# First attention layer: one values product moved a tile ahead, and the two output parts put side by side

## The chip, the cores and the metric

The kernel runs on one core of a Trainium2 chip. The metric is the device time of one execution, in microseconds (us), so lower is better. The engines are named as the profile names them: PE is TensorE (PEld its weight loads), DVE is VectorE, ACT is ScalarE, POOL is GpSimd, SP is SyncE.

## What is computed

Two transformer layers over 64 sequences of 64 tokens with 128 features (4096 tokens in all). Each layer is a cross attention and a feed-forward part, each behind a layer norm and added back to `x`. Only the first attention matters for this change:

```
qh = heads(layernorm(x) @ Wq.T);  kh = heads(ctx @ Wk.T);  vh = heads(ctx @ Wv.T)    # 16 heads of 64
scores = qh @ kh.T + mask                                                            # 64 x 64 per head
probs  = softmax(scores)
x = x + concat_heads(probs @ vh) @ Wo.T
```

After it come a feed-forward part with int8 activations and ternary weights (its scale is a quantile over all activations, so that everything before it must have ended), a second attention with 16 heads of 8, and a feed-forward part with 8 experts, of which each token uses two.

## The kernel before

The 4096 tokens are 32 tiles of 128 tokens, two sequences in each. Before the loop the weights are folded: `wa` (split_a in the profile) holds Wq and Wk multiplied together per head, `wc` (split_cd) holds Wv and Wo multiplied together per head. So a tile needs four products on PE, in the function `step0` of the TensorE block:

- `keys(t, k, q)`, L1486 to L1488: a quarter of the keys of a tile, six matmuls into PSUM bank `u_ps`. That is one bank for all quarters, so each quarter waits until ACT has copied the quarter before it to SBUF (`u_copy`, L636, semaphore `u_ready`).
- `scores(t, q)`, L1500: four matmuls into two banks. It waits for the key copies of both tiles of its pair.
- `values(t, r, s)`, L1517 to L1519: half `s` of the values of a tile (8 of the 16 heads), two banks with three matmuls each. After the second bank it raises `v_psum`. The two banks serve both halves, so a half waits until the half before it is copied out, one part by ACT (`v_copy`, L643) and one by DVE (`v_copy`, L948).
- `outputs(t, r, part)`, L1541: the probabilities times the values, in two parts of eight matmuls.

Between these stand two kinds of transposes: `xT` (L1464) of the next tile's normalised tokens, whose bank is `u_ps` as well and which waits for the last key copy, and `probsT` (L1528) of the probabilities of the tile before, which waits for POOL.

The softmax of a tile goes through three engines: DVE adds the mask (L998) and takes the maximum (L1002), POOL subtracts it (L480), ACT takes the exponential (L674), DVE sums (L1023) and inverts (L1025), POOL multiplies (L483). Then `probsT` of that tile may run, in the next step.

Each engine has a `step0` (POOL: `rows0`) of its own, written out by hand, and does its instructions in the written order; the steps meet only at semaphores. The helper `tiles` calls them for tiles 0 to 7, in a loop, and for the last tiles.

The products `keys` and `values` have float32r operands; `scores`, `outputs` and both transposes have float32 operands.

Of the kernel before, what the change touches and what calls it, by code (L numbers as in the profile page):

```python
# [28 lines left out]
W = GRP * P  # L29
# [85 lines left out]
def build(nc, a, out):  # L115
# [10 lines left out]
    def sem(name):  # L126
        if name not in sems:
            sems[name] = ctx.enter_context(nc.semaphore(name))
        return sems[name]
# [12 lines left out]
    with ctx:  # L142
# [63 lines left out]
        wc, wd = w13h[:, 0:EXP * FF], w13h[:, EXP * FF:2 * EXP * FF]  # L206
# [18 lines left out]
        ch_ring = sb("ch_ring", [P, 4, P], f32r)  # L225
        cl_ring = sb("cl_ring", [P, 4, P], f32r)
# [63 lines left out]
        ps = ctx.enter_context(nc.psum_tensor("ps", [P, 8, 512], fp32))  # L290
# [16 lines left out]
        def tiles(eng, body, last):  # L307

            for t in range(8):
                body(t, t % 4)  # L310
            with eng.Fori(2, TILES // 4 - 1) as j:
                for q in range(4):
                    body(4 * j + q, q)
            for t in range(TILES - 4, last):
                body(t, t % 4)
# [29 lines left out]
        def has(t, d=0):  # L345

            return not isinstance(t, int) or 0 <= t + d < TILES
# [265 lines left out]
        def _(act):  # L613
# [18 lines left out]
            def u_copy(t, k, q):  # L632

                act.wait_ge(sem("u_psum"), 4 * t + k + 1)
                h = HALF * (q % 2) + 2 * k
                nc.scalar.copy(u_sb[:, q // 2, h:h + 2, :].rearrange("p h k -> p (h k)"), u_bank(t, k)).then_inc(sem("u_ready"), 1)  # L636

            def v_copy(t, r, s, b):

                act.wait_ge(sem("v_psum"), 2 * t + s + 1)  # L640
                if s == 0 and has(t, -2):
                    act.wait_ge(sem("pv_done"), t - 1)
                nc.scalar.copy(vp[64 * s:64 * s + 64, r, b, :], v_ps[64 * b:64 * b + 64, :]).then_inc(sem("v_act"), 1)  # L643
# [8 lines left out]
            def step0(t, q):  # L652
                r = q % 2
                if isinstance(t, int) and t == TILES:
                    weight_sums()
                if has(t):
                    v_copy(t, r, 0, 0)
                if has(t, 1):
                    xT_copy(t + 1)
                if has(t, -1):  # L660

                    act.wait_ge(sem("pT_psum"), t)
                    if has(t, -2):
                        act.wait_ge(sem("pv_done"), t - 1)
                    nc.scalar.copy(pT[:, :, :].rearrange("p c n -> p (c n)"), pT_ps).then_inc(sem("pT_ready"), 1)  # L665
                if has(t, 2):
                    u_copy(t + 2, 0, (q + 2) % 4)
                if has(t):
                    v_copy(t, r, 1, 0)
                if has(t, 2):  # L670
                    u_copy(t + 2, 1, (q + 2) % 4)
                if has(t):
                    act.wait_ge(sem("shifted"), t + 1)
                    nc.scalar.activation(sm[:, r, :], sm[:, r, :], ACT.Exp).then_inc(sem("exped"), 1)  # L674
                if has(t, 2):
                    u_copy(t + 2, 2, (q + 2) % 4)
                    u_copy(t + 2, 3, (q + 2) % 4)

            xT_copy(0)
# [5 lines left out]

            act.wait_ge(sem("ctx_split"), GROUPS // 2)
            act.wait_ge(sem("ctx_split2"), GROUPS // 2)
            tiles(act, step0, TILES + 1)

            nc.scalar.copy(ident16[:, :], ident[:, :]).then_inc(sem("ident16_set"), 1)  # L690
# [170 lines left out]
        def _(dve):  # L861
# [121 lines left out]
            def step0(t, q):  # L983
                r = q % 2
                s3 = sm[:, r, :].rearrange("p (h k) -> p h k", k=S)

                waiting = isinstance(t, int) and t == TILES + 1
                if has(t, -2) and not waiting:
                    add0(t - 2, r)
                if has(t):  # L990
                    v_copy(t, r, 0, 1)

                    dve.wait_ge(sem("s_psum"), t + 1)
                    dve.wait_ge(sem("mask_r%d" % r), (t // 2 + 1) * 16 if isinstance(t, int) else t * 8 + 16 - 8 * r)
                    if has(t, -2):
                        dve.wait_ge(sem("pT_psum"), t - 1)
                    for s in range(2):
                        ins = nc.vector.tensor_tensor(by_slot(sm, r, s), ps[:, s, :].rearrange("p (c k) -> p c k", k=S),  # L998
                                                      absb[:, r, 0:S].unsqueeze(1).to_broadcast([P, HALF, S]), ALU.add)
                    ins.then_inc(sem("masked"), 1)  # L1000
                    dve.wait_ge(sem("masked"), t + 1)
                    nc.vector.tensor_reduce(smx[:, r, :], s3, AX.X, ALU.max).then_inc(sem("maxed"), 1)  # L1002
                    v_copy(t, r, 1, 1)
                if has(t, 2):

                    dve.wait_ge(sem("xnT_psum"), t + 1)
                    if isinstance(t, int) and t + 2 == GRP:
                        dve.wait_ge(sem("rstd_ready"), 2)
                    normalise(xn[:, r, :], t + 2, "xn_ready")
                if has(t, -3):  # L1010
                    rows0(t - 3, 1 - r)
                if has(t, -4) and not (isinstance(t, int) and t == TILES + 2):
                    largest0(t - 4)
                if isinstance(t, int) and t == TILES - 4:
                    dve.wait_ge(sem("cand0"), SAMPLE // 8)
                    sample(cand[:, 0:SAMPLE])
                if waiting:
                    ternary_weights()
                    largest0(t - 3)
                    add0(t - 2, r)  # L1020
                if has(t):
                    dve.wait_ge(sem("exped"), t + 1)
                    nc.vector.tensor_reduce(ssum[:, r, :], s3, AX.X, ALU.add).then_inc(sem("summed"), 1)  # L1023
                    dve.wait_ge(sem("summed"), t + 1)
                    nc.vector.reciprocal(sinv[:, r, :], ssum[:, r, :]).then_inc(sem("inverted"), 1)  # L1025


            for g in range(GROUPS // 2, GROUPS):
                dve.wait_ge(sem("ctx_high"), g + 1)
                cols = slice(W * g, W * g + W)  # L1030
                nc.vector.tensor_tensor(ctxl[:, cols], ctxT[:, cols], ctxh[:, cols].bitcast(fp32), ALU.subtract).then_inc(sem("ctx_split2"), 1)
            dve.wait_ge(sem("ctx_split"), GROUPS // 2)
            tiles(dve, step0, TILES + 4)

            dve.wait_ge(sem("cand0"), TILES)
# [408 lines left out]
        def _(pe):  # L1444
# [56 lines left out]
                                 u_sb[:, q // 2, HALF * s:HALF * s + HALF, k:k + 64], start=True, stop=True)  # L1501
                ins.then_inc(sem("s_psum"), 1)

            def values(t, r, s):

                pe.wait_ge(sem("ring_ready"), t + 1)
                pe.wait_ge(sem("ring_high"), t + 1)
                if s == 0 and not has(t, -1):

                    pe.wait_ge(sem("u_ready"), 2 * 4)  # L1510
                if s == 1 or has(t, -1):
                    pe.wait_ge(sem("v_act"), 2 * t + s)
                    pe.wait_ge(sem("v_dve"), 2 * t + s)
                for j in range(2):
                    heads = slice(W * (2 * s + j), W * (2 * s + j) + W)
                    dst = ps[:, 4 + j, :]
                    mm(dst, ch_ring[:, r, :], wc[:, heads], start=True, stop=False)  # L1517
                    mm(dst, ch_ring[:, r, :], wd[:, heads], start=False, stop=False)  # L1518
                    ins = mm(dst, cl_ring[:, r, :], wc[:, heads], start=False, stop=True)  # L1519
                ins.then_inc(sem("v_psum"), 1)  # L1520

            def probsT(t, r, phase):

# [34 lines left out]
            def step0(t, q):  # L1558
                r = q % 2
                if isinstance(t, int) and t == TILES:  # L1560
                    weight_sums()
                if has(t):
                    values(t, r, 0)
                    scores(t, q)
                if has(t, 1):
                    xT(t + 1, 1 - r)
                if has(t, -1):
                    probsT(t - 1, 1 - r, 0)
                if has(t, 2):
                    keys(t + 2, 0, (q + 2) % 4)  # L1570
                if has(t):
                    values(t, r, 1)
                if has(t, 2):
                    keys(t + 2, 1, (q + 2) % 4)
                if has(t, -1):
                    outputs(t - 1, 1 - r, 0)
                if has(t, 2):
                    keys(t + 2, 2, (q + 2) % 4)
                if has(t, -1):
                    outputs(t - 1, 1 - r, 1)  # L1580
                if has(t, 2):
                    keys(t + 2, 3, (q + 2) % 4)

            xT(0, 0)
            for t in range(2):
                for k in range(4):
                    keys(t, k, t)
            tiles(pe, step0, TILES + 1)

            pe.wait_ge(sem("x_added"), TILES)  # L1590
# [286 lines left out]
```

## Time and profile before

| What | Value |
|---|---|
| Time, median of 3 runs | 917.12 us (914.68 to 919.01) |
| The profiled execution's own time | 916.61 us |
| Its span, first to last instruction | 914.8 us |
| Mean granted TensorE clock | 0.892 of full |
| PE busy | 755.2 us (83%) |
| DVE, ACT, POOL busy | 661.9, 497.0, 462.5 us |

The rows of a trace give the start of a group of instructions, its length, engine, line, operation, operands and count; in brackets stands the time that the engine was idle ahead of it, and what released it. Matmuls are pipelined, so what one costs is read from its start to the start of the next. The profile also cuts the span into stretches and gives for each the busy time of every engine and the TensorE clock that was granted, where 1.00 is 2.4 GHz and 0.50 is 1.2 GHz.

### The profile page before, as it was taken

The numbers are of one execution on the slowest core, as the hardware profiler recorded it, in microseconds if no ns is written. First come the engines' busy times: TensorE is split into PE (matmuls) and PEld (weight loads), VectorE is DVE, ScalarE is ACT, GpSimd is POOL, SyncE is SP. The second block draws the span as 40 slices with busy tenths as digits, with TensorE's granted clock in tenths as the row PEclk, the third lists the DMA queues.
The fourth block names the chain that finished last, engine by engine and source line by source line (L and its number), as shares of the span: only waits on it lengthen the run. The fifth ranks groups of instructions, "written<-read, shape, count | busy, mean of one in ns | idle before, by whom it ended". The sixth has DMA issues, their size and how long they took to land.

```text
span 914.8 us, 18684 instructions
## 1 busy us (share of the span) xinstructions
PE 755.2 (83%) x5895; PEld 562.0 (61%) x5895; DVE 661.9 (72%) x1677; ACT 497.0 (54%) x946; POOL 462.5 (51%) x526
## 2 busy tenths in 40 slices
PE   5699999999999999943577457999989778999980
PEld 5567777777777777631234344666767556777760
DVE  2867777777777777877698696888996836655572
ACT  2555555555555555420783586888775535444430
POOL 0434455554445554530000128997597584777771
PEclk9999999999999999975787656999995759999995
DMA  9722222322222210020000201000000032332355
GB/s 232 163 63 63 64 65 64 81 71 65 62 62 62 62 33 4 2 93 0 1 1 1 93 0 47 2 1 2 8 25 25 28 88 56 94 91 78 89 159 161
DMA packets 77303, 53.98 MB, mean 59 GB/s; under 512 B 10508, under 2 KB 73231, under 8 KB 76848
## 3 DMA queue, kind: packets, MB, share of 16 engines
q1 hardware_dynamic: 72624, 44.54, 19.4%
q0 software_dynamic: 4608, 8.54, 2.8%
q8 instruction: 39, 0.64, 0.3%
q14 instruction: 32, 0.26, 0.1%
HBM read 23.50 MB, written 30.59 MB: 59 GB/s over the span
## 4 chain that ended last, share of the span: by engine, by line
PE 63%; DVE 15%; ACT 9%; issue 7%; DMA 3%; POOL 2%; SPq 0%; DVEq 0%; ACTq 0%; POOLq 0%
PE ps L1541 6%; PE ps L1500 6%; PE ps L1528 6%; PE ps L1486 5%; PE ps L1487 3%; PE ps L1813 3%; PE ps L1488 3%; PE ps L1517 3%; PE ps L1518 3%; PE ps L1519 3%; PE ps L1790 2%; PE ps L1792 2%; PE ps L1791 2%; PE ps L1714 2%; PE ps L1454 2%
## 5 line engine op out<-in xcount | busy, mean ns | idle before, releaser
L483 POOL TENSOR_TENSOR sm<-sm,sinv 128x1024 f32<-128x1024 f32 x32 | 61.0, 1906 | 93.1 <-DVE sinv L1025 93.1
L511 POOL TENSOR_TENSOR cs<-h,hmask 128x1024 f32<-128x1024 f32 (+1 forms) x32 | 50.5, 1578 | 107.9 <-DVE col L1190 106.7
L948 DVE COPY ctxT<-ps 64x1024 f32<-64x1024 f32 x64 | 78.5, 1227 | 32.6 <-PE ps L1519 32.0
L636 ACT COPY wide<-ps 128x512 f32<-128x512 f32 x128 | 75.2, 588 | 48.9 <-PE ps L1488 44.2
L480 POOL TENSOR_TENSOR sm<-sm,smx 128x1024 f32<-128x1024 f32 x32 | 61.0, 1906 | 77.7 <-DVE smx L1002 77.7
L599 POOL DMA_INDIRECT parts<-m_raw x80 | 79.4, 993 | 30.9 <-issue 19.3
L643 ACT COPY ctxT<-ps 64x1024 f32<-64x1024 f32 x64 | 64.3, 1005 | 48.5 <-PE ps L1519 44.4
L1486 PE MATMUL ps<-x_high,split_a 128*128 (+1 forms) x256 | 82.0, 320 | 6.7 <-ACT xnT L630 5.0
L1528 PE MATMUL ps<-ident,sm 128*128 128x128 f32 x512 | 75.2, 295 | 5.0 <-POOL sm L483 2.7
L581 POOL DMA_INDIRECT rows<-wide,slot x64 | 63.9, 999 | 23.9 <-issue 17.6
L1487 PE MATMUL ps<-x_low,split_a 128*128 (+1 forms) x256 | 73.2, 286 | 0.0
L1488 PE MATMUL ps<-x_high,split_b 128*128 (+1 forms) x256 | 73.0, 285 | 0.0
L1541 PE MATMUL ps<-ctxT,pT 128*64 128x128 f32 x1024 | 71.0, 283 | 1.1 <-ACT pT L665 1.1
L1528 PEld LDWEIGHTS ps<-ident,sm 128*128 128x128 f32 x512 | 63.5, 152 | 9.0 <-ACT sm L819 5.2
L1541 PEld LDWEIGHTS ps<-ctxT,pT 128*64 128x64 f32 x1024 | 56.2, 139 | 10.0 <-ACT pT L665 2.2
L1500 PE MATMUL ps<-wide,xnT 128*64 128x512 f32 x256 | 62.0, 605 | 0.0
L1486 PEld LDWEIGHTS ps<-x_high,split_a 128*128 128x128 f32 x256 | 49.7, 194 | 19.8 <-ACT wide L636 8.3
L843 ACT ACTIVATE sm<-ps 128x512 f32<-128x512 f32 x40 | 23.9, 598 | 67.2 <-PE ps L1792 67.2
L1400 DVE TENSOR_TENSOR cl_ring<-ps,ch_ring 128x256 fp32r<-128x256 f32 x40 | 17.0, 424 | 57.7 <-ACT ch_ring L834 56.9
L998 DVE TENSOR_TENSOR sm<-ps,absb 128x512 f32<-128x512 f32 x64 | 41.2, 686 | 22.5 <-PE ps L1500 22.3
L1517 PE MATMUL ps<-split_cd,ch_ring 128*128 128x512 f32 x128 | 51.4, 402 | 0.8 <-ACT wide L636 0.8
L1269 DVE TENSOR_REDUCE smx<-ps 128x16 f32<-128x1024 f32 x32 | 39.1, 1221 | 17.6 <-PE ps L1714 17.1
(280 smaller groups left out, 2080.3 us busy)
## 6 DMA issues: line engine op xcount, KB each, us to landing
rows<-filler SPq DMA_DIRECT2D x28, 660.0 KB, 5.5
h<-rows SPq DMA_DIRECT2D x80, 66.0 KB, 1.9
cs<-parts SPq DMA_DIRECT2D x8, 512.0 KB, 4.6
ctxT<-in_ctxT SPq DMA_DIRECT2D x2, 1024.0 KB, 10.0
ctxT<-in_ctxT SPq DMA_DIRECT2D x1, 2048.0 KB, 7.7
ctxT<-in_we SPq DMA_DIRECT2D x2, 1024.0 KB, 6.6
out<-x_sb SPq DMA_DIRECT2D x8, 256.0 KB, 2.4
parts<-m_raw POOLq DMA_INDIRECT x80, 2.4
```

The source lines that it names most:

```text
L581: nc.gpsimd.indirect_dma_start(xs[:, :], bass.IndirectOffsetOnAxis(ap=slot[:, k, t:t + 1], axis=0), row[k][:, t, :], None, bounds_check=RO ...
L599: nc.gpsimd.indirect_dma_start(ybuf[:, :], bass.IndirectOffsetOnAxis(ap=at[:, D:D + 1].bitcast(i32), axis=0), at[:, 0:D], None, bounds_che ...
L636: nc.scalar.copy(u_sb[:, q // 2, h:h + 2, :].rearrange("p h k -> p (h k)"), u_bank(t, k)).then_inc(sem("u_ready"), 1)
L643: nc.scalar.copy(vp[64 * s:64 * s + 64, r, b, :], v_ps[64 * b:64 * b + 64, :]).then_inc(sem("v_act"), 1)
L948: nc.vector.tensor_copy(vp[64 * s:64 * s + 64, r, b, :], v_ps[64 * b:64 * b + 64, :]).then_inc(sem("v_dve"), 1)
L1486: mm(dst, mTh[:, h, :], ctxh[:, cols], start=True, stop=False)
L1487: mm(dst, mTh[:, h, :], ctxl[:, cols], start=False, stop=False)
L1488: ins = mm(dst, mTl[:, h, :], ctxh[:, cols], start=False, stop=True)
L1500: ins = mm(ps[64 * b:64 * b + 64, s, :], xnT[:, 64 * b:64 * b + 64], u_sb[:, q // 2, HALF * s:HALF * s + HALF, k:k + 64], start=True, stop ...
L1517: mm(dst, ch_ring[:, r, :], wc[:, heads], start=True, stop=False)
L1528: ins = nc.tensor.transpose(pT_ps[:, P * c:P * c + P], sm[:, r, P * c:P * c + P], ident[:, :])
L1541: ins = mm(o_ps[64 * b:64 * b + 64, 0:D], pT[:, c, 64 * b:64 * b + 64], vp[:, r, b, D * c:D * c + D], start=(c == 0), stop=(c == HALF - 1))
```

## The change

On PE, a step runs `scores`, `xT`, `probsT`, then a quarter of the keys, the first bank of the second half of values, a quarter of the keys, the second bank, a quarter of the keys, both output parts in a row, then the first bank of the next tile's first half of values, the last quarter of the keys, and the second bank. ACT and DVE copy the first half of the next tile's values at the end of a step, where they copied the tile's own at its start. ACT takes the third key copy ahead of the exponential. The first tile's first half stands ahead of the loop on all three engines. No arithmetic is added or removed.

```
 # ScalarE
-                if has(t):
-                    v_copy(t, r, 0, 0)
...
+                if has(t, 2):
+                    u_copy(t + 2, 2, (q + 2) % 4)
                 if has(t):
                     act.wait_ge(sem("shifted"), t + 1)
                     nc.scalar.activation(sm[:, r, :], sm[:, r, :], ACT.Exp).then_inc(sem("exped"), 1)
+                if has(t, 1):
+                    v_copy(t + 1, 1 - r, 0, 0)
                 if has(t, 2):
-                    u_copy(t + 2, 2, (q + 2) % 4)
                     u_copy(t + 2, 3, (q + 2) % 4)
 # VectorE
                 if has(t):
-                    v_copy(t, r, 0, 1)
...
+                if has(t, 1):
+                    v_copy(t + 1, 1 - r, 0, 1)
                 if has(t):
                     dve.wait_ge(sem("exped"), t + 1)
                     nc.vector.tensor_reduce(ssum[:, r, :], s3, AX.X, ALU.add).then_inc(sem("summed"), 1)
 # TensorE
-            def values(t, r, s):
+            def values(t, r, s, j):
...
                 if s == 1 or has(t, -1):
-                    pe.wait_ge(sem("v_act"), 2 * t + s)
-                    pe.wait_ge(sem("v_dve"), 2 * t + s)
-                for j in range(2):
...
+                    if j == 0:
+                        pe.wait_ge(sem("v_act"), 2 * t + s)
+                        pe.wait_ge(sem("v_dve"), 2 * t + s)
...
+                if j == 1:
+                    ins.then_inc(sem("v_psum"), 1)
...
                 if has(t):
-                    values(t, r, 0)
                     scores(t, q)
...
                 if has(t):
-                    values(t, r, 1)
+                    values(t, r, 1, 0)
                 if has(t, 2):
                     keys(t + 2, 1, (q + 2) % 4)
-                if has(t, -1):
-                    outputs(t - 1, 1 - r, 0)
+                if has(t):
+                    values(t, r, 1, 1)
                 if has(t, 2):
                     keys(t + 2, 2, (q + 2) % 4)
                 if has(t, -1):
+                    outputs(t - 1, 1 - r, 0)
                     outputs(t - 1, 1 - r, 1)
+                if has(t, 1):
+                    values(t + 1, 1 - r, 0, 0)
                 if has(t, 2):
                     keys(t + 2, 3, (q + 2) % 4)
+                if has(t, 1):
+                    values(t + 1, 1 - r, 0, 1)
```

How the instructions stand, at three places of the loop over tiles. First PE, in the middle of a step: the last row of each piece is the first matmul of the third quarter of the keys, and the rows ahead of it are what PE does just before. Before the change that is the end of the second quarter of the keys and an output part:

```order
236 L1486 MATMUL ps<-x_high,split_a 128x256
237 L1487 MATMUL ps<-x_low,split_a 128x256
238 L1488 MATMUL ps<-x_high,split_b 128x256
239 L1541 MATMUL ps<-ctxT,pT 64x128 x8
240 L1486 MATMUL ps<-x_high,split_a 128x256
```

In the changed kernel it is the second bank of the values' second half (keys are now L1490 to L1492, values L1521 to L1523):

```order
232 L1492 MATMUL ps<-x_high,split_b 128x256
233 L1521 MATMUL ps<-split_cd,ch_ring 128x512
234 L1522 MATMUL ps<-split_cd,ch_ring 128x512
235 L1523 MATMUL ps<-split_cd,cl_ring 128x512
236 L1490 MATMUL ps<-x_high,split_a 128x256
```

The values' second half ended ahead of the second quarter of the keys and now ends right ahead of the third; the output part has gone from between.

Second, ACT, one step, from the transposed tokens' copy (xnT) on; wide is a key copy, ctxT a copy of values, pT the probabilities' copy, ACTIVATE the exponential. Before:

```order
56 L630 COPY xnT<-ps 128x128
57 L665 COPY pT<-ps 128x1024
58 L636 COPY wide<-ps 128x512
59 L643 COPY ctxT<-ps 64x1024
60 L636 COPY wide<-ps 128x512
61 L674 ACTIVATE sm<-sm 128x1024
62 L636 COPY wide<-ps 128x512 x2
63 L643 COPY ctxT<-ps 64x1024
```

And in the changed kernel:

```order
56 L630 COPY xnT<-ps 128x128
57 L663 COPY pT<-ps 128x1024
58 L636 COPY wide<-ps 128x512
59 L643 COPY ctxT<-ps 64x1024
60 L636 COPY wide<-ps 128x512 x2
61 L674 ACTIVATE sm<-sm 128x1024
62 L643 COPY ctxT<-ps 64x1024
63 L636 COPY wide<-ps 128x512
```

The last key copy of a step stood ahead of the next tile's values copy and now stands behind it; the copy of the second half still stands between the first and the second key copy.

Third, DVE, the end of a step. Before:

```order
122 L940 MAX absb<-absb 128x8
123 L942 COPY cs<-absb 128x8
124 L1023 TENSOR_REDUCE ssum<-sm 128x16
125 L1025 RECIPROCAL sinv<-ssum 128x16
126 L911 TENSOR_TENSOR x_sb<-x_sb,ps 128x128
```

And in the changed kernel:

```order
122 L942 MAX absb<-absb 128x8
123 L944 COPY cs<-absb 128x8
124 L950 COPY ctxT<-ps 64x1024
125 L1026 TENSOR_REDUCE ssum<-sm 128x16
126 L1028 RECIPROCAL sinv<-ssum 128x16
```

The copy of the next tile's values now stands ahead of the softmax sum of this tile.

## Rows read from the trace of the kernel before

**Rows 1.** The page, busy time by engine: us, share of the span, instructions.
```profile
PE 755.2 (83%) x5895; PEld 562.0 (61%) x5895; DVE 661.9 (72%) x1677; ACT 497.0 (54%) x946; POOL 462.5 (51%) x526
```

**Rows 2.** Stretches: length, busy us of PE, PEld, DVE, ACT, POOL, clock, DMA.
```profile
161.00:184.00 23.00, 23.00 (x179) 17.20 (x176) 17.73 (x36) 13.82 (x20) 11.35 (x14) 1.00 0.32 78
```

**Rows 3.** Timeline of PE, one step: start, us, engine, line, operation, count.
```profile
154.28 1.94 PE L1500 MATMUL ps<-wide,xnT 128*64 128x512 f32 x8
...
156.32 1.04 PE L1528 MATMUL ps<-ident,sm 128*128 128x128 f32 x8
157.11 0.36 PE L1486 MATMUL ps<-x_high,split_a 128*128 x1
...
157.91 0.40 PE L1517 MATMUL ps<-split_cd,ch_ring 128*128 128x512 f32 x1
...
159.29 0.28 PE L1486 MATMUL ps<-x_high,split_a 128*128 x1
...
160.09 1.09 PE L1541 MATMUL ps<-ctxT,pT 128*64 128x128 f32 x16
161.16 0.39 PE L1486 MATMUL ps<-x_high,split_a 128*128 x1
161.38 0.28 PE L1487 MATMUL ps<-x_low,split_a 128*128 x1
161.50 0.28 PE L1488 MATMUL ps<-x_high,split_b 128*128 x1
...
162.07 1.09 PE L1541 MATMUL ps<-ctxT,pT 128*64 128x128 f32 x16
163.09 0.38 PE L1486 MATMUL ps<-x_high,split_a 128*128 x1
...
165.37 1.94 PE L1500 MATMUL ps<-wide,xnT 128*64 128x512 f32 x8
```

**Rows 4.** Timeline of ACT, the same step.
```profile
158.30 0.59 ACT L636 COPY wide<-ps 128x512 f32<-128x512 f32 x1
159.49 1.01 ACT L643 COPY ctxT<-ps 64x1024 f32<-64x1024 f32 x1 [0.60 <-PE ps L1519]
160.52 0.58 ACT L636 COPY wide<-ps 128x512 f32<-128x512 f32 x1
```

**Rows 5.** Timeline of DVE and POOL, the same step.
```profile
159.49 1.23 DVE L948 COPY ctxT<-ps 64x1024 f32<-64x1024 f32 x1 [0.51 <-PE ps L1519]
...
162.23 1.21 DVE L1023 TENSOR_REDUCE ssum<-sm 128x16 f32<-128x1024 f32 x1
...
163.48 0.25 DVE L1025 RECIPROCAL sinv<-ssum 128x16 f32<-128x16 f32 x1
...
163.81 1.91 POOL L483 TENSOR_TENSOR sm<-sm,sinv 128x1024 f32<-128x1024 f32 x1 [2.84 <-DVE sinv L1025]
```

**Rows 6.** Timeline of PE and POOL in the last steps, where no keys are left.
```profile
380.49 1.97 PE L1541 MATMUL ps<-ctxT,pT 128*64 128x128 f32 x32
...
382.39 0.50 PE L1517 MATMUL ps<-split_cd,ch_ring 128*128 128x512 f32 x1
...
385.32 1.90 POOL L483 TENSOR_TENSOR sm<-sm,sinv 128x1024 f32<-128x1024 f32 x1 [2.71 <-DVE sinv L1025]
...
387.28 0.98 PE L1528 MATMUL ps<-ident,sm 128*128 128x128 f32 x7 [1.37 <-POOL sm L483]
```

**Rows 7.** Later: PE after idle times, and stretches around them (columns as above).
```profile
474.55 0.39 PE L1667 MATMUL ps<-w1q,qT 128*128 128x512 bf16 x1 [1.69 <-DVE cs L1216]
...
652.83 0.45 PE L1737 MATMUL ps<-ident,wide 128*128 128x128 f32 x1 [1.33 <-DVE x_sb L1265]
653.07 1.91 PE L1528 MATMUL ps<-ident,sm 128*128 128x128 f32 x8
...
475.00:482.00 7.00, 6.74 (x24) 5.34 (x24) 5.91 (x24) 3.57 (x7) 0.00 (x0) 0.51 0.01 4
...
652.50:656.00 3.50, 3.17 (x15) 3.06 (x15) 3.38 (x7) 1.35 (x3) 0.00 (x0) 0.52 0.00 0
```

More of the change, by code:

```diff
@@ L687, in _ @@
             act.wait_ge(sem("ctx_split2"), GROUPS // 2)
+            v_copy(0, 0, 0, 0)
             tiles(act, step0, TILES + 1)
@@ L1032, in _ @@
             dve.wait_ge(sem("ctx_split"), GROUPS // 2)
+            v_copy(0, 0, 0, 1)
             tiles(dve, step0, TILES + 4)
@@ L1511, in values @@
                 if s == 1 or has(t, -1):
-                    pe.wait_ge(sem("v_act"), 2 * t + s)
-                    pe.wait_ge(sem("v_dve"), 2 * t + s)
-                for j in range(2):
[L1515 to L1520, printed above, removed]
+                    if j == 0:
+                        pe.wait_ge(sem("v_act"), 2 * t + s)
+                        pe.wait_ge(sem("v_dve"), 2 * t + s)
+                heads = slice(W * (2 * s + j), W * (2 * s + j) + W)
+                dst = ps[:, 4 + j, :]
+                mm(dst, ch_ring[:, r, :], wc[:, heads], start=True, stop=False)
+                mm(dst, ch_ring[:, r, :], wd[:, heads], start=False, stop=False)
+                ins = mm(dst, cl_ring[:, r, :], wc[:, heads], start=False, stop=True)
+                if j == 1:
+                    ins.then_inc(sem("v_psum"), 1)
             def probsT(t, r, phase):
@@ L1587, in _ @@
                     keys(t, k, t)
+            values(0, 0, 0, 0)
+            values(0, 0, 0, 1)
             tiles(pe, step0, TILES + 1)
```

## The prediction

> **What bounds the kernel now.** I read the page's busy times first: PE is the busiest engine, 755.2 of 914.8 us [rows 1]. That is a mean over stages, so I cut the first attention into stretches of 23 us. From 69 to 368 us all thirteen of them have PE busy 23.00 of 23.00 us at clock 1.00; one stands for them [rows 2]. There PE is the bound: a step takes 165.37 − 154.28 = 11.09 us [rows 3], and the timeline of PE in it shows no idle time. So two things count: PE work that goes away, and new idle time of PE. The order lists in the section on the change show what moves; the timelines of ACT, DVE and POOL say how long each hand-over takes.
>
> The reader should see one detail in rows 3 and 4. The second half of the values ends where the keys go on, at 159.29. ACT starts to copy it at 159.49 (1.01 us), then copies a key quarter (160.52, 0.58 us, to 161.10), and at 161.16 PE starts the third quarter of the keys, which needs that copy. PE fills these 1.87 us with a key quarter and an output part, and has nothing to spare.
>
> **What the change removes.** All matmuls stay. The scores and the transposes already stood side by side; what merges is the two output parts. Apart they take 161.16 − 160.09 = 1.07 and 163.09 − 162.07 = 1.02 us [rows 3], together 382.39 − 380.49 = 1.90 us [rows 6], which is 0.19 less. One passage from float32r to float32 and one back go as well. The first keys matmul behind an output part takes 0.22 us to the next start, the second 0.12 [rows 3], so a passage costs 0.10; I take as much for the way in. Saved: 0.19 + 0.20 = 0.39 us a step, on PE's path.
>
> **What it adds.** Three waits on PE, each worked out from the same hand-overs, which the edit leaves as they are.
>
> First, the third key quarter. Its key copy still stands on ACT behind the copy of the values' second half, but that half now ends right ahead of it: no work of PE lies between. The 1.87 us from 159.29 to 161.16 become idle: 1.87 us a step.
>
> Second, the second key quarter needs the first key copy, which ends at 158.30 + 0.59 = 158.89; with the same 0.06 us of hand-over PE could start at 158.95. Between the first and second quarter now stands one bank of values, not two: half of 159.29 − 157.91, or 0.69 us, so PE arrives at 157.91 + 0.69 = 158.60 and waits 0.35 us.
>
> Third, the transposes of the probabilities. DVE now copies the next tile's values ahead of the softmax sum, and these values are PE's last work of a step. From their end the chain is: 0.20 to the start of the copy (159.29 to 159.49), 1.23 for it and 0.03 to the next instruction, 1.25 from the sum to the inverse (162.23 to 163.48), 0.33 to POOL's multiply (163.81) [rows 3, 5], 1.96 from there to the transposes (385.32 to 387.28, where PE waited for just this) [rows 6]. That is 5.00 us. Against it PE has the scores and the token transpose, 156.32 − 154.28 = 2.04 us [rows 3], and 0.10 for a passage. So PE waits 2.9 us. In every second step part of it comes earlier: the scores of an even tile need the last key copy, which ACT now makes behind the same values' copy, 1.87 us after the values' end. That lies inside the 2.9 us and adds nothing; in odd steps the scores cover it.
>
> Who else is behind a waiting instruction? On DVE the sum, the inverse and the addition of the output wait with the copy; the addition is wanted only by the output parts, which PE reaches after three key quarters. On ACT the exponential stands ahead of the new copy. POOL's ring copies for the next values stand behind its multiply as before and are wanted only at the step's end. No DMA is moved: SP's mask loads hang on the mask addition and follow the step. I cost these at nothing, since all of it runs beside PE's idle time.
>
> Sum of a step: 1.87 + 0.35 + 2.9 − 0.39 = 4.7 us. The keys run a tile pair ahead, so 30 of 32 steps have this form: 30 × 4.7 = 141 us. The step would be 15.8 us long.
>
> **The clock.** PE would be idle for 1.9 and 2.9 us in each step, and the trace shows what idle times do. After 1.69 us idle the granted clock fell from 1.00, and the stretch from 475 to 482 us has 0.51; after 1.33 us it fell too, and the stretch from 652.5 to 656 has 0.52; after 1.37 us the eight transposes at 387.28 still ran at full speed [rows 6, 7]. So idle times as long as the ones to come have cost the clock. The price: eight transposes take 1.91 us at the lower level [rows 7] and 1.04 at the higher [rows 3], 1.84 times as long. The shorter spell is (1 − 0.52) / 0.5 × 3.5 = 3.4 us long and costs 3.4 × (1 − 1/1.84) = 1.5 us if PE works throughout. The bounds are no spell at all, 0, and the longer kind once a step, 7 × (1 − 0.51) / 0.5 × 0.457 = 3.1 us, 94 in all. I take one short spell a step, 30 × 1.5 = 46 us, because one step has two idle times above 1.69 us, and because part of a spell is itself filled with waits that don't depend on the clock.
>
> One rule speaks against this term. The Trainium skill (TensorE: Matmul & The Clock Gate, section "Why this matters for your kernels") says that the clock stays up as long as idle gaps between bursts of matmuls stay under about 3 us; none here is longer than that, so by the rule the term would be 0. The trace differs: 1.69 us went ahead of a fall [rows 7].
>
> Forecast: the profiled execution took 916.6 us (0.5 below the median of 917.1, so no correction). 916.6 + 141 + 46 = 1104 us.
>
> **The rivals.**
> *The clock stays up.* All three waits come, but the clock stays at 1.00 through them: 916.6 + 141 = 1058 us. For it: 1.37 us did no harm, and in odd and even steps the idle time is cut differently. Against it: 1.33 and 1.69 us did harm. The skill's rule just named is this rival's.
> *The clock falls twice as far.* The long spell in each step: 916.6 + 141 + 94 = 1152 us. Against it: the spell from 652.5 us, after one idle time of 1.33 us, was half as long [rows 7].
> *Only ACT's waits count.* If DVE had the sum done before the copy, the third wait would shrink to the 1.87 us of even steps: 0.94 on average. The step gains 1.87 + 0.35 + 0.94 − 0.39 = 2.8 us, in all 83: 1000 us. Against it: DVE's list has the copy ahead of the sum.
> *Faster.* The joined output block is the whole effect: 916.6 − 30 × 0.39 = 905 us. It decides at the third key quarter: the wait there must fall below 0.39 us, so ACT would need the copies of 1.01 and 0.58 us done within that time of the values' end. The two take 1.59 us of work alone [rows 4], so I see no way to it.
>
> **How the numbers follow.** Forecast 0.62 (its own range 1075 to 1135); clock stays 0.24; long spells 0.06; only ACT's waits 0.05; faster 0.02; waits that just cancel the gain 0.01. The range 1045 to 1135 takes in the first two, with some 10 us off the waits at the low end, and leaves out the long spells and the small cases. A measurement of this kernel tells a change from none at about 0.5%, here 4.6 us. Slower by more: 0.62 + 0.24 + 0.06 + 0.05 = 0.97; faster by more 0.02; between 0.01.
>
> **What would show it.** Right, if PE in the changed kernel is idle ahead of the third key quarter for about 1.9 us, released by an ACT key copy, and ahead of the probabilities' transposes for about 2.9 us (in even steps split with the scores), released by POOL; if the output parts stand as one block of 1.9 us; if DVE's sum starts right behind its copy of values; and if stretches of the stage show a mean clock of 0.7 to 0.9. The clock term is wrong if these stretches show 1.00. The whole is wrong if PE is still busy for 23 of 23 us there, or if the sum stands ahead of the copy in the trace.

## The result and the profile after

The changed kernel takes 1085.85 us (median of 4 runs, 1078.28 to 1086.31), the kernel before 915.9 us beside it: a ratio of 1.183, with a 95% interval of 1.177 to 1.189. It is slower by 170 us. The forecast was 1104 us, with a range of 1045 to 1135. The ratios in this text leave out the executions that count as slowed, the medians hold all, and for three kernels of the experiments (e4_pe_only, e6_last_key_copy and e7_split_bank) the profiled execution is one slowed behind the first attention, so that only the attention is read from it.

The page of the changed kernel, busy time by engine, answers to [rows 1]:

```profile
PE 793.7 (73%) x5893; PEld 585.0 (54%) x5895; DVE 660.0 (61%) x1677; ACT 495.1 (46%) x946; POOL 461.0 (43%) x526
```

DVE, ACT and POOL work as long as before, within 2 us each. PE is busy 38.5 us longer, though the change adds no matmul, and its share falls to 73%: that points to both idle time and a lower clock. The stage shows whether they are there. First PE's waits from 52 to 552 us in the changed kernel (waiting engine and line, what released it, us in total, times, longest):

```profile
PE ps L1490 <- ACT wide L636: 52.7, 45, 1.7
PE ps L1533 <- POOL sm L483: 52.3, 30, 2.6
PE ps L1504 <- ACT wide L636: 24.6, 15, 1.8
```

L1490 is the first matmul of a key quarter, L1533 the transposes of the probabilities, L1504 the scores. In the kernel before, PE has no such wait in the steps from 54.4 to 376 us. Where they stand shows in the timeline of PE over two steps in which the clock stayed up (start, length, engine, line, in brackets the idle time ahead):

```profile
511.30 1.94 PE L1504 MATMUL ps<-wide,xnT 128*64 128x512 f32 x8 [1.58 <-ACT wide L636]
...
514.44 1.09 PE L1533 MATMUL ps<-ident,sm 128*128 128x128 f32 x8 [0.94 <-POOL sm L483]
...
516.55 0.39 PE L1523 MATMUL ps<-split_cd,cl_ring 128*128 128x512 f32 x1
517.12 0.39 PE L1490 MATMUL ps<-x_high,split_a 128*128 128x256 f32 x1 [0.18 <-ACT wide L636]
...
518.40 0.39 PE L1523 MATMUL ps<-split_cd,cl_ring 128*128 128x512 f32 x1
520.49 0.38 PE L1490 MATMUL ps<-x_high,split_a 128*128 128x256 f32 x1 [1.70 <-ACT wide L636]
...
525.58 1.94 PE L1504 MATMUL ps<-wide,xnT 128*64 128x512 f32 x8
...
530.37 1.09 PE L1533 MATMUL ps<-ident,sm 128*128 128x128 f32 x8 [2.59 <-POOL sm L483]
...
533.05 0.38 PE L1490 MATMUL ps<-x_high,split_a 128*128 128x256 f32 x1 [0.18 <-ACT wide L636]
...
536.42 0.38 PE L1490 MATMUL ps<-x_high,split_a 128*128 128x256 f32 x1 [1.70 <-ACT wide L636]
...
543.16 1.94 PE L1504 MATMUL ps<-wide,xnT 128*64 128x512 f32 x8 [1.58 <-ACT wide L636]
```

The pair of steps is 543.16 − 511.30 = 31.86 us long, 15.93 a step, where [rows 3] has 11.09. The wait ahead of the third key quarter (1.70) stands in both steps, so does a small one ahead of the second (0.18). The wait for the probabilities is 2.59 in the odd step; in the even one it is split, 1.58 ahead of the scores and 0.94 ahead of the transposes.

What ACT does between 518.40 and 520.49 is the copy of the values' second half and, behind it, the key copy for which PE waits:

```profile
518.82 1.00 ACT L643 COPY ctxT<-ps 64x1024 f32<-64x1024 f32 x1 [1.75 <-PE ps L1523]
519.85 0.59 ACT L636 COPY wide<-ps 128x512 f32<-128x512 f32 x1
```

The chain behind the 2.59 us, in the timelines of DVE and then of POOL and PE in another step of the changed kernel, one after the other:

```profile
257.42 1.23 DVE L950 COPY ctxT<-ps 64x1024 f32<-64x1024 f32 x1 [4.04 <-PE ps L1523]
258.57 1.20 DVE L1026 TENSOR_REDUCE ssum<-sm 128x16 f32<-128x1024 f32 x1
259.81 0.25 DVE L1028 RECIPROCAL sinv<-ssum 128x16 f32<-128x16 f32 x1
```

```profile
260.14 1.90 POOL L483 TENSOR_TENSOR sm<-sm,sinv 128x1024 f32<-128x1024 f32 x1 [9.79 <-DVE sinv L1028]
```

```profile
262.10 1.29 PE L1533 MATMUL ps<-ident,sm 128*128 128x128 f32 x8 [2.59 <-POOL sm L483]
263.04 0.56 PE L1490 MATMUL ps<-x_high,split_a 128*128 x1
263.40 0.41 PE L1491 MATMUL ps<-x_low,split_a 128*128 x1
```

From the start of DVE's copy to the transposes it is 262.10 − 257.42 = 4.68 us; the forecast had 1.26 + 1.25 + 0.33 + 1.96 = 4.80. DVE had been idle for 4.04 us ahead of the copy: had the sum stood first, there was time for it (e1 below tries this). Behind this wait the key matmuls take 0.41 us where they take 0.28 at full clock. The stretches around it say the same. A row has the length of the stretch, the busy us of PE, PEld, DVE, ACT and POOL, and then the clock; the last row is the whole stage:

```profile
262.75:266.25 3.50, 3.50 (x17) 3.19 (x15) 1.18 (x1) 1.60 (x2) 3.02 (x4) 0.52 0.60 158
259.00:262.75 3.75, 1.16 (x9) 0.79 (x8) 3.28 (x9) 0.27 (x1) 2.61 (x4) 1.00 0.00 0
...
52.00:552.00 500.00, 370.44 (x2537) 269.32 (x2535) 252.86 (x467) 192.54 (x269) 165.67 (x202) 0.94 0.16 36
```

The granted clock falls to 0.50 nineteen times from 52 to 552 us; in the kernel before it stayed at 1.00 in this stage [rows 2]. Each such time at the lower clock is called a spell here. Thirteen of the falls come in the last 0.7 us of a wait of 2.59 us or up to 1.2 us behind it, the other six up to 1.7 us behind a wait of 1.70 us. A step without such a spell has 15.93 us, all 29 steps from 53.94 to 543.16 us, which hold the nineteen spells, have 16.87 us on average. So the balance of these 29 steps is: (15.93 − 11.09) × 29 = 140 us from the waits, (16.87 − 15.93) × 29 = 27 us from the clock. Their sum, 167 us, is nearly all of the 169.7 us by which the two profiled executions differ (1086.31 and 916.61).

### The profile page after: what moved, and what is told of

Read it like the earlier page. It is cut to its first block, busy times and chain, and to the rows that moved or that the text cites. A ratio compares the mean times of both kernels' runs of the same rounds, so it can differ in the third digit from the quotient of the medians.

```text
span 1084.4 us, 18751 instructions
## 1 busy us (share of the span) xinstructions
PE 793.7 (73%) x5893; PEld 585.0 (54%) x5895; DVE 660.0 (61%) x1677; ACT 495.1 (46%) x946; POOL 461.0 (43%) x526
## 4 chain that ended last, share of the span: by engine, by line
PE 35%; issue 25%; DVE 19%; POOL 9%; ACT 8%; DMA 2%; DVEq 0%; SPq 0%; POOLq 0%; ACTq 0%
PE ps L1533 4%; POOL sm L483 3%; PE ps L1824 3%; POOL sm L480 3%; PE ps L1546 3%; PE ps L1490 2%; PE ps L1801 2%; DVE ctxT L950 2%; DVE ssum L1026 2%; PE ps L1521 2%; DVE cs L1220 2%; PE ps L1802 2%; PE ps L1803 2%; PE ps L1725 2%; PE ps L1491 2%
## 5 line engine op out<-in xcount | busy, mean ns | idle before, releaser
L1490 PE MATMUL ps<-x_high,split_a 128*128 (+1 forms) x256 | 86.1, 336 | 59.5 <-ACT wide L636 54.4
L1533 PE MATMUL ps<-ident,sm 128*128 128x128 f32 x512 | 84.2, 318 | 58.7 <-POOL sm L483 56.7
L1533 PEld LDWEIGHTS ps<-ident,sm 128*128 128x128 f32 x512 | 67.7, 162 | 68.2 <-POOL sm L483 58.3
L1490 PEld LDWEIGHTS ps<-x_high,split_a 128*128 128x128 f32 x256 | 54.3, 212 | 84.1 <-ACT wide L636 76.3
L1504 PE MATMUL ps<-wide,xnT 128*64 128x512 f32 x256 | 62.0, 604 | 24.6 <-ACT wide L636 24.6
L1491 PE MATMUL ps<-x_low,split_a 128*128 (+1 forms) x256 | 77.3, 302 | 0.0
L1492 PE MATMUL ps<-x_high,split_b 128*128 (+1 forms) x256 | 76.8, 300 | 0.0
L663 ACT COPY pT<-ps 128x1024 f32<-128x1024 f32 x32 | 32.4, 1014 | 93.9 <-PE ps L1533 93.9
L1546 PEld LDWEIGHTS ps<-ctxT,pT 128*64 128x64 f32 x1024 | 64.0, 152 | 6.1 <-ACT pT L663 1.9
L1521 PE MATMUL ps<-split_cd,ch_ring 128*128 128x512 f32 x128 | 58.1, 454 | 0.8 <-ACT wide L636 0.8
L1491 PEld LDWEIGHTS ps<-x_low,split_a 128*128 128x128 f32 x256 | 54.3, 212 | 2.1
L1492 PEld LDWEIGHTS ps<-x_high,split_b 128*128 128x128 f32 x256 | 53.9, 211 | 0.0
```

Source lines behind the costliest of these rows:

```text
L1490: mm(dst, mTh[:, h, :], ctxh[:, cols], start=True, stop=False)
L1491: mm(dst, mTh[:, h, :], ctxl[:, cols], start=False, stop=False)
L1492: ins = mm(dst, mTl[:, h, :], ctxh[:, cols], start=False, stop=True)
L1533: ins = nc.tensor.transpose(pT_ps[:, P * c:P * c + P], sm[:, r, P * c:P * c + P], ident[:, :])
L1546: ins = mm(o_ps[64 * b:64 * b + 64, 0:D], pT[:, c, 64 * b:64 * b + 64], vp[:, r, b, D * c:D * c + D], start=(c == 0), stop=(c == HALF - 1))
```

## The experiments

The theory was that the orders of copies on ACT and DVE make the waits of PE, and that the idle time then lowers the clock. The rivals were that the waits are one chain, in which another takes the place of the one removed, and that the order on PE itself is what costs. The step times below are read from the starts of the scores.

**e1_sum_first.** DVE makes the sum and the inverse first:

```
+                if has(t):
+                    dve.wait_ge(sem("exped"), t + 1)
+                    nc.vector.tensor_reduce(ssum[:, r, :], s3, AX.X, ALU.add)...
...
                 if has(t, 1):
                     v_copy(t + 1, 1 - r, 0, 1)
-                if has(t):
-                    dve.wait_ge(sem("exped"), t + 1)
...
```

> The changed kernel with one move undone on VectorE: the softmax sum and inverse stand ahead of the copy of the next tile's values. Theory (three separate waits on PE): the wait ahead of the probabilities' transposes, 2.59 us in one step and 0.94 in the next, goes; the wait for the last key copy ahead of the scores (1.57 us every second step) and that ahead of the third key quarter (1.70 us each step) stay. A pair of steps falls from 31.9 to 28.3 us where the clock is up, 30 x 1.76 = 53 us in all: about 1033 us, down to 1010 if spells of the lower clock go with it. Rival (the waits are one chain, another takes the place of the one removed): a step stays within 0.5 us of 16.9 and the time above 1070 us.

1010.86 us in its one run. The waits of PE from 52 to 480 us in this kernel:

```profile
PE ps L1490 <- ACT wide L636: 55.0, 58, 1.7
PE ps L1504 <- ACT wide L636: 24.6, 15, 1.8
PE ps L1533 <- POOL sm L483: 0.7, 1, 0.7
```

POOL's 52.3 us are gone and the two other rows stand as they were: the wait has its own cause, and nothing takes its place. The step is 14.42 us on average, a pair without spells about 28 us; the clock falls 6 times instead of 19, so the time reaches the low end of what was expected. All six falls come up to 1.7 us behind the wait of 1.70 us ahead of the third key quarter, as in this row of PE and the stretch behind it:

```profile
135.23 0.39 PE L1490 MATMUL ps<-x_high,split_a 128*128 128x256 f32 x1 [1.70 <-ACT wide L636]
...
136.75:140.25 3.50, 3.50 (x29) 2.99 (x26) 1.47 (x2) 1.03 (x2) 0.85 (x1) 0.51 0.00 0
```

So in this kernel, in which no wait of the stage is longer than 1.8 us, the clock still falls, though not behind every such wait.

**e2_key_copy_first.** ACT copies the second key quarter ahead of the values' second half:

```
-                if has(t):
-                    v_copy(t, r, 1, 0)
                 if has(t, 2):
                     u_copy(t + 2, 1, (q + 2) % 4)
+                if has(t):
+                    v_copy(t, r, 1, 0)
```

> The changed kernel with one order turned on ScalarE: the copy of the second key quarter stands ahead of the copy of the values' second half. Theory: the wait of 1.70 us ahead of the third key quarter falls to about 0.2 us (the key copy alone, 0.59 us and hand-overs, against one bank of values), the other waits stay. 30 x 1.5 = 45 us: about 1041 us, less if spells of the lower clock go too. Rival (VectorE's copy of the same values, or the chain behind it, holds PE anyway): the wait moves to the next values or to the transposes and the time stays above 1070 us.

1019.7 us in its one run. PE's waits from 52 to 486 us:

```profile
PE ps L1533 <- POOL sm L483: 52.2, 30, 2.6
PE ps L1504 <- ACT wide L636: 24.6, 15, 1.8
PE ps L1490 <- ACT wide L636: 4.1, 21, 0.3
```

The key quarters now wait 4.1 us instead of 52.7, and the rest is unmoved; the 0.18 us ahead of the second key quarter is still there. The clock falls 8 times, each time behind a wait of 2.59 us. The time is 21 us under the figure expected at the same clock.

**e6_last_key_copy.** ACT copies the last key quarter ahead of the next tile's values. This asks whether the scores' 1.58 us are a cost of their own.

```
-                if has(t, 1):
-                    v_copy(t + 1, 1 - r, 0, 0)
                 if has(t, 2):
                     u_copy(t + 2, 3, (q + 2) % 4)
+                if has(t, 1):
+                    v_copy(t + 1, 1 - r, 0, 0)
```

> The changed kernel with one order turned on ScalarE: the copy of the last key quarter stands ahead of the copy of the next tile's first half. Theory (the wait ahead of the scores lies inside the wait for the probabilities): the scores' 1.57 us go, the transposes of those steps wait 2.5 us where they waited 0.94, and a pair of steps stays at 31.9 us where the clock is up: 1075 to 1095 us, with the clock free to move either way since the idle times are cut differently. Rival (the two waits add up): 1.57 us every second step go, 24 us, about 1062 us.

1094.01 us, ratio to the kernel before 1.194 (1.187 to 1.202). PE's waits from 52 to 562 us, and the stage in one stretch:

```profile
PE ps L1533 <- POOL sm L483: 76.3, 30, 2.6
PE ps L1490 <- ACT wide L636: 51.4, 31, 1.7
PE ps L1504 <- issue: 0.8, 5, 0.2
```

```profile
52.00:562.00 510.00, 383.23 (x2543) 286.71 (x2542) 252.94 (x467) 197.55 (x269) 165.51 (x202) 0.90 0.15 35
```

The scores' 24.6 us went to the transposes to the microsecond (52.3 + 24.6 = 76.9): this wait did lie inside the other, and taking it away gains nothing. It even loses 8 us, and all five runs lie above all four of the changed kernel. With one wait of 2.54 us in every step the clock falls in 28 of the 29 steps, instead of 19, and these steps together are 6 us longer in the profile.

**e5_filled_wait.** The odd steps' idle time is filled with matmuls whose result nobody reads:

```
+                if has(t, -1) and has(t, 1) and q % 2 == 1:
+                    if has(t, -2):
+                        pe.wait_ge(sem("pT_ready"), t - 1)
+                    for n in range(18):
+                        mm(pT_ps[:, 0:2 * P], mTh[:, 0, :], ctxh[:, 0:2 * P], start=True, stop=True)
                 if has(t, -1):
                     probsT(t - 1, 1 - r, 0)
```

> The changed kernel with 18 extra matmuls (256 columns, float32r, written to a bank that the transposes overwrite, so that no result depends on them) in every second step, where PE sits idle for 2.59 us ahead of the probabilities' transposes. At 0.117 us each they take 2.1 us and fit into the idle time. Theory (this idle time lowers the clock): the 20 spells of the lower clock between 52 and 560 us go almost all, the steps become 14.3 and 17.6 us, and the time falls by up to 29 us to about 1057 us although PE does more. Rival (the other idle times, 1.70 us in each step and 1.57 in every second, lower it, or the clock costs nothing): spells stay and the time stays at 1080 to 1090 us.

1079.95 us, ratio to the kernel before 1.182 (1.174 to 1.189), against 1.183 for the changed kernel. The stage in one stretch:

```profile
52.00:540.00 488.00, 388.36 (x2804) 285.22 (x2803) 252.93 (x467) 190.42 (x268) 165.63 (x202) 0.97 0.15 37
```

A half confirmation. The wait of the odd steps falls from 2.59 to 0.44 us, and in the same 29 steps the spells fall from 19 to 8. There is none in the first eleven of them (53.23 to 230.81 us), which are 14.3 and 17.6 us long as expected (two, at 17.8, a little longer). The others stay, and the 29 steps get 11 us shorter, not 29. The intervals of the two ratios overlap, so in the whole time no gain is shown. All eight falls that are left come up to 1.7 us behind the wait of 1.70 us ahead of the third key quarter. With e1 and e2 this shows that in these kernels the clock falls behind either of the two waits, 2.59 and 1.70 us, without the other.

**e3_all_orders.** PE's order as changed, all three copies turned as in e1, e2 and e6.

> The changed order of PE with all three copies turned on the other engines: the sum ahead of VectorE's copy, the second key copy ahead of the copy of the second half, the last key copy ahead of the copy of the next tile's first half. Theory: only small waits are left (about 0.2 us ahead of the second and third key quarter and of the scores of even tiles), the joined output block saves 0.39, a step takes 10.9 to 11.2 us, clock 1.00 throughout: 910 to 920 us, as before the change or a little faster. Rival (the order on PE itself costs time, not the queues of the others): above 950 us.

925.4 us, ratio 1.006 (1.0015 to 1.0105). PE's waits from 52 to 396 us:

```profile
PE ps L1490 <- ACT wide L636: 5.6, 29, 0.3
PE ps L1504 <- issue: 0.8, 5, 0.2
PE ps L1533 <- POOL sm L483: 0.3, 1, 0.3
```

So 160 of the 170 us go away with the order of three copies on two other engines; the clock stays at 1.00 with the long waits gone. But most steps take about 11.46 us, not 10.9 to 11.2 (with six that are 0.2 longer and a first one of 12.0 the average is 11.54): the time lies just above what was expected, and the kernel is still a little slower than before. The timeline of PE in this kernel shows what the waits' own figures leave out:

```profile
207.70 0.39 PE L1523 MATMUL ps<-split_cd,cl_ring 128*128 128x512 f32 x1
208.27 0.39 PE L1490 MATMUL ps<-x_high,split_a 128*128 x1 [0.18 <-ACT wide L636]
208.49 0.28 PE L1491 MATMUL ps<-x_low,split_a 128*128 x1
208.61 0.28 PE L1492 MATMUL ps<-x_high,split_b 128*128 x1
```

Values matmuls follow each other at 0.23 us, so the keys would start at 207.93; they start 0.34 later, though only 0.18 are shown as idle. And the first matmul behind the wait takes 0.22 to the next, the second 0.12; these 0.10 us are called the restart here. A wait called 0.18 us costs 0.34 + 0.10 = 0.44 us. The third key quarter has a smaller one of 0.24 (209.55, 209.92, 210.15 in the same timeline). The two are 0.68 us a step; less the 0.34 us that the joined output parts save (e7 below) that is 0.34, of the 0.37 by which this step is longer than before.

**e4_pe_only.** The kernel before, with PE alone changed so that work covers each copy. `values` makes one bank for each call, as in the change:

```
                 if has(t):
-                    values(t, r, 0)
                     scores(t, q)
...
                 if has(t):
-                    values(t, r, 1)
+                    values(t, r, 1, 0)
+                    values(t, r, 1, 1)
                 if has(t, 2):
                     keys(t + 2, 1, (q + 2) % 4)
                 if has(t, -1):
                     outputs(t - 1, 1 - r, 0)
+                    outputs(t - 1, 1 - r, 1)
                 if has(t, 2):
                     keys(t + 2, 2, (q + 2) % 4)
-                if has(t, -1):
-                    outputs(t - 1, 1 - r, 1)
+                if has(t, 1):
+                    values(t + 1, 1 - r, 0, 0)
                 if has(t, 2):
                     keys(t + 2, 3, (q + 2) % 4)
+                if has(t, 1):
+                    values(t + 1, 1 - r, 0, 1)
...
```

> The kernel before with PE alone changed: both banks of the second half ahead of the second key quarter as before, the output parts joined ahead of the third key quarter, the next tile's first half split around the last key quarter; ScalarE and VectorE in the order of before. Theory: the output block of 1.90 us covers the copies of 1.87 us, no wait above 0.2 us is left, and the step falls from 11.09 by up to 0.39 us: 904 to 912 us, about 1% faster than before. Rival (the joined block saves nothing, the bound lies elsewhere): 914 to 920 us. Third case: ScalarE's copy ahead of the last key copy holds the scores of even tiles by some 1.6 us every second step, 24 us: about 935 us.

920.67 us against 917.0 for the kernel before, ratio of the comparison 0.9993 (0.9945 to 1.0042): no difference shown, so the expectation of 904 to 912 us missed. Most steps are 10.97 and 11.02 us against 11.09, but five of 29 take 11.21, so that the average is 11.03 and some 2 us are gained in the stage. The joined block does take its 1.90 us, but the last key quarter, behind the first bank of the next values, is late:

```profile
206.26 0.39 PE L1519 MATMUL ps<-split_cd,cl_ring 128*128 128x512 f32 x1
206.63 0.38 PE L1486 MATMUL ps<-x_high,split_a 128*128 x1
206.85 0.28 PE L1487 MATMUL ps<-x_low,split_a 128*128 x1
```

It comes 0.14 us behind the pace of 0.23 and then takes 0.10 us more for its first matmul. That gives back 0.24 of the 0.34 us that the joined block saves (e7).

**e7_split_bank.** The same with one matmul more ahead of that key quarter (the last argument of `values`, against e4, is 0 for the first matmul of the bank and 1 for the other two):

```
                 if has(t, 1):
                     values(t + 1, 1 - r, 0, 0)
+                    values(t + 1, 1 - r, 0, 1, 0)
                 if has(t, 2):
                     keys(t + 2, 3, (q + 2) % 4)
                 if has(t, 1):
-                    values(t + 1, 1 - r, 0, 1)
+                    values(t + 1, 1 - r, 0, 1, 1)
```

> The kernel before with PE alone changed, as the run e4_pe_only, but with one matmul of the second bank of the next tile's first half ahead of the last key quarter and two behind it. In e4_pe_only the last key quarter came 0.14 us late and its first matmul took 0.10 us more. Theory: 0.23 us more of work ahead of it hides that copy, the scores of even tiles wait some 0.3 us: steps of 10.75 and 11.05 us where e4_pe_only has 10.97 and 11.02 and the kernel before 11.09; 30 x 0.19 = 6 us off the time before, about 911 us. Rival (the 0.24 us only move ahead of the scores): steps of 11.0 us and 914 to 918 us.

909.78 us against 916.58, ratio 0.993 (0.989 to 0.997): 0.7% faster than the kernel before, little, but the interval leaves out 1. The timeline of PE at that place:

```profile
203.76 0.39 PE L1486 MATMUL ps<-x_high,split_a 128*128 x1
203.98 0.28 PE L1487 MATMUL ps<-x_low,split_a 128*128 x1
...
205.27 0.40 PE L1518 MATMUL ps<-split_cd,ch_ring 128*128 128x512 f32 x1
205.51 0.29 PE L1486 MATMUL ps<-x_high,split_a 128*128 x1
205.64 0.28 PE L1487 MATMUL ps<-x_low,split_a 128*128 x1
```

The keys at 205.51 follow at the full pace of 0.24, and their first matmul takes 0.13 to the next. Most steps are 10.75 and 11.03 us: the first shows the saving of the joined block, 0.34 us; the second loses 0.28 again to the scores, which wait for the last key copy. Five steps take 11.22. Over 29 steps the saving is 5 us, near the 6.8 us between the medians.

## Why the prediction came out as it did

The direction was right, and so was the mechanism of the waits: three waits of PE, two of them on ACT's copies and one on the chain DVE, POOL, PE, at the places named, with the sum right behind DVE's copy. The two long ones were each taken away by itself (e1, e2), and its own rows went, no others. The short one ahead of the second key quarter was not taken away with this order of PE; it stayed in e2 and e3. The statement that the scores' wait lies inside the one for the probabilities was shown by e6. The saving of 0.39 us for the joined block was nearly right, 0.34 in e7.

Two terms were mis-sized. The waits: forecast 4.7 us a step, measured 4.84. Start to start, with 0.23 us for the last values matmul, the three themselves are as forecast or a little less: 1.86 ahead of the third key quarter (518.40 to 520.49), 0.34 ahead of the second (516.55 to 517.12), and 2.75 for the probabilities (525.58 to 530.37, less the 2.04 of before). What was missing is the restart, 0.10 us for the first matmul of each of the two key quarters behind a wait, which e3 shows without the long waits: 1.86 + 0.34 + 2.75 + 0.20 − 0.34 = 4.81. That the sum of the waits still came out at 140 us, where 141 were forecast, is partly luck: a step lost a little more, and 29 steps have this form, not 30.

The clock was the step that missed: forecast 46 us, one spell in each of 30 steps at 1.5 us. Measured 27 us in 19 spells, 1.4 us each. So the price of a spell was right and the number too high. That is where the 18 us between forecast and result lie, and why the stage's mean clock is 0.94 and not the 0.7 to 0.9 that the prediction gave as a sign. This sign did not even fit the forecast: e6, with a spell in 28 of 29 steps, has 0.90, so one spell a step gives only the upper end.

The time alone, 1086 us, lies between the forecast and the rival in which the clock stays up (1058 us); it is the rows of the clock that decide against this rival. The Trainium skill's rule (TensorE: Matmul & The Clock Gate, section "Why this matters for your kernels") would keep it up, since no idle time of the stage reaches 3 us; the trace disagrees, with 0.52 from 262.75 us on after 2.59 us, with 28 falls in e6 at 2.54 us a step, and with 0.51 from 136.75 us on in e1 after 1.70 us. The rival "only ACT's waits" falls with the timeline of DVE, and "faster" with the result itself; even in e3, with only the small waits left, this order of PE has 11.46 us a step.

What stays open is why some idle times lower the clock and others of the same length do not: the same 2.59 us stand ahead of 530.37 without a fall and ahead of 262.10 with one. So the number of spells could not be worked out from the lengths of the waits.

## What to carry to other kernels

Where an engine is full, an instruction moved on it is priced by the queues of the others: look for the copy that the next product needs, see what stands ahead of it on its engine, and ask what work of the full engine covers the two together. Here 1.87 us of cover were moved away from one copy and a copy was put ahead of a softmax sum, for a saving of 0.34 us. A gain from fewer passages between kinds of matmuls is real, but small against a wait: in e4 one product that came 0.14 us late cost 0.24 us with its restart, most of what was saved.

## What was not expected of the hardware

A wait of PE cost more here than its idle time in the profile: 0.18 us shown as idle was 0.34 us from the expected start and 0.44 us with the slower first matmul behind it (e3). The way in which an idle time is cut changed the clock: e6, with one wait of 2.54 us ahead of the transposes in each step, has 28 spells at the lower clock and 1094 us, where the same idle time, cut into 1.58 and 0.94 us in every second step, has 19 and 1086. Waits of 1.70 us were enough for a fall (six in e1, eight in e5), though most of them had none. And matmuls whose result nobody reads, put into an idle time, brought the spells from 19 to 8 at no cost in time.
